# Expert attention: block-diagonal keys folded to half the columns and written by GpSimd

## The edit

`kblk` shrinks from 16 to 8 head columns: head h of rows 0 to 63 and head h + 8 of rows 64 to 127 share the columns of h. The scores of a batch row are then two matmuls of 64 rows and 256 columns, one for each half of the rows, into one PSUM bank each, where it was one matmul of 128 rows and 512 columns into one bank. A tile's scores thus fill both banks, and the matmuls of the next tile wait for this tile's subtraction, no longer for that of the tile before. The output product of tile n-4 moves ahead of the scores. GpSimd writes `kblk` as eight products of `kt` with a column of a 0/1 constant per half of the tokens (all 128 rows, 512 columns each), in place of sixteen transfers from SyncE; it does so between its loads of weights, in program order.

```diff
--- before.py
+++ after.py
@@ -47,7 +47,7 @@
     ("ident", 128), ("c128", 128), ("j128", 128), ("c96", 96), ("j96", 128), ("heads64", 128), ("headq", 64),
     ("c64", 64), ("j64", 64), ("ones", 128), ("before", 128), ("upto", 128),
     ("pair1", 128), ("pair2", 128), ("pair4", 128), ("pair8", 128), ("pair16", 128),
-    ("rank", 64),
+    ("rank", 64), ("own8", 8),
 ])
 VEC, N_VEC = columns([(n, 1) for n in (
     "x_g", "x_b", "l_g", "l_b", "qn_g", "kn_g", "bo0", "ffn_w", "alpha", "bq3", "bo3",
@@ -1762,14 +1762,17 @@
         kt = sb("kt", [128, TOK])
         k_ready, k_saved, k_spread = sem("k"), sem("ks"), [sem("kspread0"), sem("kspread1")]
 
-        def spread_keys(sp, e, h):
+        def spread_keys(pool, s_ready, e, h):
 
             k = slice(h * HALF, (h + 1) * HALF)
-
-            sp.wait_ge(k_saved, e * 2 + (h + 1))
-            for head in range(HS):
-                r = slice(head * DHS, (head + 1) * DHS)
-                sp.dma_start(kblk[r, head, k], kt[r, k]).then_inc(k_spread[h], 16)
+            pool.wait_ge(k_saved, e * 2 + (h + 1))
+            if e > 0:
+                pool.wait_ge(s_ready, e * NT + (4 * h + 4 - NT))
+            for g in range(HS // 2):
+                nc.gpsimd.tensor_scalar(kblk[:, g, k], kt[:, k], C("own8")[:, g:g + 1], None,
+                                        ALU.mult).then_inc(k_spread[h], 1)
+
+        KEYS = HS // 2
 
         by_group = vblk[:, :, :, :].rearrange("p j n (d g) -> p j n d g", g=4)
 
@@ -1797,7 +1800,9 @@
 
             h_ps, k_ps, centred_ps, var_ps = ips("qk_v"), ips("s"), ips("t_o"), ips("ot_y")
             bank = lambda pair, n: pair[:, n, :]
-            qk_ps, v_ps, s_ps = bank(h_ps, 0), bank(h_ps, 1), [bank(k_ps, 0), bank(k_ps, 1)]
+            qk_ps, v_ps = bank(h_ps, 0), bank(h_ps, 1)
+            by_heads = lambda t: t.rearrange("p (r h) k -> p r h k", r=2)
+            s_ps = k_ps[:, :, 0:HS // 2 * NQ].rearrange("p r (h k) -> p r h k", k=NQ)
             t_ps, o_ps, ot_ps, y_ps = bank(centred_ps, 0), bank(centred_ps, 1), bank(var_ps, 0), bank(var_ps, 1)
             l_ps = o_ps[:, 0:NT * EXPERTS].rearrange("p (t e) -> p t e", t=NT)
             h_ready, h_saved, l_ready, g_ready, g_saved = sem("h"), sem("hs"), sem("l"), sem("g"), sem("gs")
@@ -1862,25 +1867,30 @@
 
             @block.gpsimd
             def _(pool):
-                with pool.Fori(1, EXPERTS) as e:
+                def next_weights(e):
 
                     pool.wait_ge(k_saved, e * 2)
-                    nc.gpsimd.dma_start(w_k[:, :], dram["qkvo"][bass.ds(e, 1), :, 0:129]).then_inc(k_in, 16)
+                    nc.gpsimd.dma_start(w_k[:, :], dram["qkvo"][e, :, 0:129]).then_inc(k_in, 16)
+
+                def rest_of_weights(e):
 
                     pool.wait_ge(q_saved, e * 2)
                     pool.wait_ge(v_ready, e * 2)
-                    nc.gpsimd.dma_start(w_qv[:, :], dram["qkvo"][bass.ds(e, 1), :, 129:386]).then_inc(qv_in, 16)
+                    nc.gpsimd.dma_start(w_qv[:, :], dram["qkvo"][e, :, 129:386]).then_inc(qv_in, 16)
 
                     pool.wait_ge(wo_ready, e * 1)
-                    nc.gpsimd.dma_start(w_next[:, :], dram["qkvo"][bass.ds(e, 1), :, 386:515]).then_inc(next_in, 16)
+                    nc.gpsimd.dma_start(w_next[:, :], dram["qkvo"][e, :, 386:515]).then_inc(next_in, 16)
+
+                spread_keys(pool, s_ready, 0, 0)
+                spread_keys(pool, s_ready, 0, 1)
+                for e in range(1, EXPERTS):
+                    next_weights(e)
+                    spread_keys(pool, s_ready, e, 0)
+                    rest_of_weights(e)
+                    spread_keys(pool, s_ready, e, 1)
 
             @block.sync
             def _(sp):
-                spread_keys(sp, 0, 0)
-                spread_keys(sp, 0, 1)
-                with sp.Fori(1, EXPERTS) as e:
-                    for h in range(2):
-                        spread_keys(sp, e, h)
                 out = dram["out"].rearrange("(t p) d -> p t d", p=128)
                 for h in range(2):
 
@@ -1913,12 +1923,25 @@
                             t = n
                             if t % 4 == 0:
                                 pe.wait_ge(q_saved, e * 2 + (t // 4 + 1))
-                                pe.wait_ge(k_spread[t // 4 % 2], e * (16 * HS) + 16 * HS * (t // NT + 1))
-                            reach(pe, sub_ready, e * NT + (t - 1))
-                            for b in range(BT):
-                                at = t % NT * 128 + b * NQ
-                                mm = nc.tensor.matmul(s_ps[t % 2][b * NQ:(b + 1) * NQ, :], qt[:, at:at + NQ],
-                                                      kblk[:, :, at:at + NQ], start=True, stop=True)
+                                pe.wait_ge(k_spread[t // 4 % 2], e * KEYS + KEYS * (t // NT + 1))
+                            reach(pe, sub_ready, e * NT + t)
+                        if live(e, n - 4):
+                            t = n - 4
+                            if t % NT == 0:
+                                pe.wait_ge(wo_ready, e + (t // NT + 1))
+                            pe.wait_ge(ot_saved, e * NT + (t + 1))
+
+                            pe.wait_ge(acc_ready, e * NT + (t + 1))
+                            nc.tensor.matmul(y_ps[:, 0:128], ot[:, t % 2, :], w_o[:, 0:128],
+                                             start=True, stop=True).then_inc(y_ready, 1)
+                        if live(e, n):
+                            t = n
+                            for r in range(2):
+                                rows = slice(r * 64, (r + 1) * 64)
+                                for b in range(BT):
+                                    at = t % NT * 128 + b * NQ
+                                    mm = nc.tensor.matmul(s_ps[b * NQ:(b + 1) * NQ, r, :, :], qt[rows, at:at + NQ],
+                                                          kblk[rows, :, at:at + NQ], start=True, stop=True)
                             mm.then_inc(s_ready, 1)
                         if isinstance(e, int) and e < 0 and n == 8:
                             turn_gates()
@@ -1937,15 +1960,6 @@
                             pe.wait_ge(q_saved, e * 2 + 4)
                             nc.tensor.matmul(qk_ps[:, :], w_k[:, 0:128], half(S.xn, 0),
                                              start=True, stop=True).then_inc(k_ready, 1)
-                        if live(e, n - 4):
-                            t = n - 4
-                            if t % NT == 0:
-                                pe.wait_ge(wo_ready, e + (t // NT + 1))
-                            pe.wait_ge(ot_saved, e * NT + (t + 1))
-
-                            pe.wait_ge(acc_ready, e * NT + (t + 1))
-                            nc.tensor.matmul(y_ps[:, 0:128], ot[:, t % 2, :], w_o[:, 0:128],
-                                             start=True, stop=True).then_inc(y_ready, 1)
                         if live(e, n - 3):
                             t = n - 3
                             pe.wait_ge(on_ready, e * NT + (t + 1))
@@ -2036,12 +2050,12 @@
                         if n == 7 and second_keys(e):
                             act.wait_ge(k_ready, e * 2 + 4)
 
-                            reach(act, k_spread[1], e * (16 * HS) + 16 * HS)
+                            reach(act, k_spread[1], e * KEYS + KEYS)
                             nc.scalar.activation(half(kt, 1), qk_ps[:, :], ACT.Identity,
                                                  bias=w_k[:, 128:129]).then_inc(k_saved, 1)
                         if n == 11 and first_keys(e):
                             act.wait_ge(k_ready, e * 2 + 5)
-                            act.wait_ge(k_spread[0], e * (16 * HS) + 32 * HS)
+                            act.wait_ge(k_spread[0], e * KEYS + 2 * KEYS)
                             nc.scalar.activation(half(kt, 0), qk_ps[:, :], ACT.Identity,
                                                  bias=w_k[:, 128:129]).then_inc(k_saved, 1)
                         if live(e, n - 1):
@@ -2079,12 +2093,12 @@
                         if live(e, n):
                             t = n
                             dve.wait_ge(s_ready, e * NT + (t + 1))
-                            s = s_ps[t % 2][:, :].rearrange("p (h k) -> p h k", h=HS)
-                            nc.vector.tensor_reduce(nmax[:, t % 2, :], s, AX.X, ALU.max).then_inc(max_ready, 1)
+                            top = nmax[:, t % 2, :].rearrange("p (r h) -> p r h", r=2)
+                            nc.vector.tensor_reduce(top, s_ps, AX.X, ALU.max).then_inc(max_ready, 1)
                             dve.wait_ge(max_ready, e * NT + (t + 1))
                             reach(dve, t_ready, e * NT + (t - 1))
-                            nc.vector.tensor_tensor(p[:, t % 2, :, :], s,
-                                                    nmax[:, t % 2, :].unsqueeze(2).to_broadcast([128, HS, NQ]),
+                            nc.vector.tensor_tensor(by_heads(p[:, t % 2, :, :]), s_ps,
```

(4 more changed lines are left out.)

## The computation

```python
def expert_step(acc, params):
    qw, qb_, kw, kb_, vw, vb_, ow, ob_, g = params
    q = (x @ qw.T + qb_).reshape(B, S, H, Dh).transpose(0, 2, 1, 3)   # H = 16 heads of Dh = 8
    k = (x @ kw.T + kb_).reshape(B, S, H, Dh).transpose(0, 2, 1, 3)   # S = 32 tokens of a batch row
    v = (x @ vw.T + vb_).reshape(B, S, H, Dh).transpose(0, 2, 1, 3)
    scores = jnp.einsum('bhqd,bhkd->bhqk', q, k) * scale
    p = jax.nn.softmax(scores, axis=-1)
    o = jnp.einsum('bhqk,bhkd->bhqd', p, v)
    o = o.transpose(0, 2, 1, 3).reshape(B, S, E) @ ow.T + ob_
    return (acc + o * g[..., None], None)
out, _ = jax.lax.scan(expert_step, zeros, (qW, qb, kW, kb, vW, vb, oW, ob, gates))
```

## The kernel as it stood

| | |
|---|---|
| median of 3 runs | 828.15 us (820.15 to 830.98) |
| profiled execution | 820.53 us, its span 818.9 us |
| busy over the span | PE 87%, DVE 58%, ACT 47%, POOL 13% |
| window 640 to 790 us (experts) | PE busy 25.00 of every 25.00 us, granted clock 1.00 |
| the same, POOL | 1.07 to 1.61 us busy of 25 |
| issue of `w_qv` by POOL | at 655.55, 683.09, 710.62 us, and so on |
| issue of `w_qv`, time of the instruction | 538 ns |

### One profiled run, no edit

The page is one execution under the profiler, slowest core; times in us unless marked ns, Lnnn a source line. Parts: engine busy times, 40 slices in busy tenths (PEclk is TensorE's granted clock), DMA queues, the critical chain, the costliest instruction groups (busy, mean ns, idle before and its releaser), DMA issues. The chain is left out here.

```text
span 818.9 us, 16882 instructions
## 1 busy us (share of the span) xinstructions
PE 714.0 (87%) x6024; PEld 436.0 (53%) x6024; DVE 472.9 (58%) x1234; ACT 388.9 (47%) x961; POOL 103.9 (13%) x126
## 2 busy tenths in 40 slices
PE   4679998879998679999986865978799999999997
PEld 1245664666775545755652423942455555555554
DVE  1988953355655225443443438543567777777876
ACT  3557874326555433122223342033456667676764
POOL 0223341011222100000000002920000000000000
PEclk9868999899999979999999968899899999999999
DMA  8900000000000079110000000000101111111110
GB/s 252 343 11 1 2 2 2 0 1 1 1 1 1 0 197 202 42 54 27 27 0 0 2 2 1 1 14 0 27 20 31 26 29 32 29 25 30 32 22 28
DMA packets 10276, 31.10 MB, mean 38 GB/s; under 512 B 3089, under 2 KB 5137, under 8 KB 9105
## 3 DMA queue, kind: packets, MB, share of 16 engines
q1 hardware_dynamic: 9330, 28.34, 13.4%
q0 software_dynamic: 896, 2.11, 1.0%
HBM read 25.72 MB, written 0.52 MB: 32 GB/s over the span
## 5 line engine op out<-in xcount | busy, mean ns | idle before, releaser
L1190 ACT ACTIVATE f2b_sil<-f2b_g_ps 128x512 f32<-128x512 f32 (+1 forms) x48 | 28.6, 596 | 94.5 <-PE f2b_u_ps L1170 94.5
L2083 DVE TENSOR_REDUCE e5d_nmax<-e5d_s_ps 128x16 f32<-128x512 f32 x64 | 44.3, 691 | 43.7 <-PE e5d_s_ps L1920 43.0
L1920 PE MATMUL e5d_s_ps<-kblk,e5d_qt 128*32 128x512 f32 x512 | 68.3, 605 | 0.0
L1211 DVE TENSOR_TENSOR f2b_hid<-f2b_sil,f2b_u_ps 128x512 f32<-128x512 f32 (+1 forms) x48 | 32.8, 686 | 53.9 <-ACT f2b_sil L1190 53.9
L2029 ACT ACTIVATE e5d_p<-e5d_p 128x512 f32<-128x512 f32 x64 | 40.3, 630 | 32.7 <-DVE e5d_p L2086 32.7
L1169 PE MATMUL f2b_g_ps<-f_xr,f_gu_w 128*128 128x512 f32 (+1 forms) x96 | 50.2, 604 | 1.1 <-DVE f2b_hid L1211 1.1
L1170 PE MATMUL f2b_u_ps<-f_xr,f_gu_w 128*128 128x512 f32 (+1 forms) x96 | 49.8, 601 | 0.0
L1963 PE MATMUL e5d_t_o_ps<-vblk,e5d_pt 128*32 128x36 f32 x2048 | 47.1, 247 | 0.3 <-ACT e5d_pt L2051 0.2
L1178 PEld LDWEIGHTS f2b_d_ps<-f_down_w,f2b_hid 128*128 128x128 f32 (+1 forms) x384 | 44.1, 191 | 4.0 <-issue 4.0
L2086 DVE TENSOR_TENSOR e5d_p<-e5d_s_ps,e5d_nmax 128x512 f32<-128x512 f32 x64 | 44.3, 692 | 3.3
L1947 PEld LDWEIGHTS e5d_ot_y_ps<-e5d_w_o,e5d_ot 128*128 128x128 f32 x128 | 20.1, 188 | 47.0 <-issue 46.2
(11 more groups left out here) (395 smaller groups left out, 1467.0 us busy)
## 6 DMA issues: line engine op xcount, KB each, us to landing
ytm<-in_y_tm SPq DMA_DIRECT2D x8, 873.0 KB, 22.3
wd<-in_wd SPq DMA_DIRECT2D x1, 5120.0 KB, 35.1
kblk<-e_kt SPq DMA_DIRECT2D x256, 16.0 KB
yT<-in_y_t SPq DMA_DIRECT2D x1, 3084.0 KB
f_gu_w<-in_gate_up SPq DMA_DIRECT2D x8, 352.0 KB, 3.0
f_down_w<-in_down SPq DMA_DIRECT2D x8, 192.0 KB, 3.0
wts<-in_wts SPq DMA_DIRECT2D x1, 1433.0 KB, 11.8
w_qv<-in_qkvo POOLq DMA_DIRECT2D x8, 128.5 KB, 2.6
```

Source lines behind the costliest of these rows:

```text
L1920: mm = nc.tensor.matmul(s_ps[t % 2][b * NQ:(b + 1) * NQ, :], qt[:, at:at + NQ], kblk[:, :, at:at + NQ], start=True, stop=True)
L2083: nc.vector.tensor_reduce(nmax[:, t % 2, :], s, AX.X, ALU.max).then_inc(max_ready, 1)
```

## Forecast, written ahead of the run

The prediction took TensorE, without a gap in the expert stage, as the bound, newly stalled by the late `w_qv` load. It summed 828 + 21 us of stalls, less some 3 at the stage's ends, to 846 us, range 833 to 870.

## Measured

The kernel now needs 14.7% more time.

| | before | after |
|---|---|---|
| median | 824.16 us (820.15 to 830.98, 4 runs) | 940.86 us (935.44 to 948.72, 4 runs) |
| ratio | | 1.147, 95% interval 1.142 to 1.153 |
| span of the profiled execution | 818.9 us | 934.3 us |
| distance of two `w_qv` issues (one expert) | 27.54 us | 44.50 us |
| POOL busy | 103.9 us | 294.9 us |

The change made the kernel 14.7% slower. The ratio is taken over the fast executions alone and lies above the quotient of the two medians, 1.142, which take in the slower ones. Seven expert periods of 17.0 us more are 119 us; the medians differ by 117 us, the two profiled spans by 115 us.

What follows compares the result with a forecast made beforehand.

Steps and rivals of the forecast that it cites:

- `w_qv` as the binding load: Expert stage: `w_qv` issued behind eight products, so TensorE stalls about 3 us for each of seven experts, 21 us in all.
- in case a product cost 1.05 us or more: Alternative case on GpSimd: with products this dear, both key halves bind and 875 us follow; no chance of its own given.
- The price of a product: GpSimd's product in the key spread: 0.55 to 0.6 us each, taken from a one-input operation of 4112 columns in 3.64 us.
- the prediction's own sum: Wait for `w_qv`: 4.6 + 0.5 + 2.6 + 0.2 = 7.9 us where 4.3 stood; whole kernel 828 + 21 less some 3, 846 us.
- The fold gives nothing: Scores on TensorE: up to 0.5 us a round could go, but a quarter to half a microsecond per expert is left.
- The reason given: Scores fill both banks and wait for this round's subtraction: 3.5 us subtraction to subtraction where TensorE would need 2.3.
- The transfers removed were off the path: Key transfers from SyncE: claimed to be off the path; no gain was counted for removing them.

## Looking back

### Why the kernel became slower, and where the prediction went wrong

The change folded the block-diagonal keys to half their columns, let GpSimd write them as eight products per key half in place of transfers, and left GpSimd's weight loads behind those products in program order. The kernel went from 824.16 to 940.86 us. It had been predicted at 846 us, 833 to 870.

**The main cause is that the weight loads stand behind the products on GpSimd.** An expert's 16 products take two times 12.3 us, which its 27.5 us period can hold. But `w_qv` was issued only behind the eight products that follow the keys of round 11, 12.4 us after these keys were written, and TensorE, two rounds on, waited 9.4 us for it; `w_k` was issued behind the next eight products, for another 3.8 us. With only the issue order changed, and the products as they were, the kernel took 825.59 us, 1.007 times the kernel before: of the 14.7% lost, 0.7% was left. The direction and this mechanism were predicted, for `w_qv` as the binding load and for both loads in case a product cost 1.05 us or more.

**The price of a product was mis-sized, and this is the step that failed.** The prediction took 0.55 to 0.6 us from the only one-input operation with a scalar in the trace, 4112 columns in 3.64 us, so 4.6 us for eight products. A product took 1.56 us, 2.8 times the lower figure, and eight took 12.3 us. With these in place of the 4.6 us, the prediction's own sum gives about 902 us (an estimate: 828 + 7 x 11 - 3). That row was an instruction with two operations (add, then multiply); the product has one. Measured side by side on 512 columns, the one-operation product took 1566 ns, a two-operation form 620 ns on float32 and on 8-bit data alike, a copy 608 ns and a two-input product with the column spread out 1042 ns. With nothing changed but a second multiplication by 1.0, the product took 691 ns and the kernel 864.54 us. So 76 of the 117 us hang on that form. They are no share beside that of the issue order but lie inside it: the price makes a stall only where a load stands behind the products. A constant in place of the column saved only 0.07 us. The trace had warned of 1.38 us for a two-input product; the prediction used the low row for the sum and gave 875 us, outside its range, for a price of 1.05 us or more.

**Two terms were left out of the sum.** One is the wait for `w_k`: it was kept for the case of a dear product, and came to 23.3 us over six experts. The other is the clock after a stall; the prediction counted a wait as its own length. In the kernel with the second multiplication, where the product was near the predicted price and `w_k` never waited for, the waits for `w_qv` were 3.3 us each, as the prediction had them, 23.3 us in all. Yet it took 44 us more than the kernel before in the same set of runs. TensorE idled 3.3 us for `w_qv` and resumed at a granted clock of 0.50, 1.2 GHz: a pair of query matmuls took 2.07 us instead of 1.12, and the stretch to the next scores 4.98 us instead of 2.61. Over the seven experts these stretches cost 14.7 us. In the changed kernel both stalls of an expert paid this: 4.29 against 2.61 us behind `w_qv`, and 4.37 against 2.89 us from the key matmul that waited for `w_k` to the next scores. The account of its period is then 9.4 + 3.8 us of waits and 1.7 + 1.5 us of half clock, 16.4 of the 17.0 us that it grew. The Trainium skill, "TensorE: Matmul & The Clock Gate", section "Part 1: The HAM clock gate (the "warmup" mystery)", lists 1.2 GHz as the clock of an idle array. The changed kernel's trace agrees: over the 6 us in which a wait of 9.39 us for `w_qv` ended, the granted clock was 0.50.

**The fold gives nothing, which was predicted nearly right.** A quarter to half a microsecond per expert was to be left of a possible 4. With folded scores and transfers alone the kernel took 821.8 us, a ratio of 1.000 (0.995 to 1.005), and an expert 27.59 us against 27.54. The scores did fall from 1.07 to 0.66 us, since the two row halves run together. The reason given, a wait for this tile's subtraction instead of the last one's, is half of what the trace shows: the output product, now ahead of the scores, also waits for VectorE's accumulation, so that a plain round became longer, 2.98 us against 2.78. How much of this is the new place of the output product was not tested.

**The transfers removed were off the path**, as predicted: before the change TensorE was busy in every one of the 150 us looked at, and with the transfers put back and the fold kept it waited for the keys once in the whole stage, 0.7 us.

### What to carry to other kernels

Before work is put on an idle engine, list what that engine issues later in its program, and when each load is needed; here moving the issues ahead of the work took the loss from 14.7% to 0.7%, with the work as dear as before. Price an operation by a row of the same form, operations and all, and when rows disagree by a factor of two, let the range hold both. When a wait is put into an engine that was full, add the half-clock stretch behind it to the wait; here it was 1.0 to 2.4 us a stall, and not less behind the shorter waits for `w_qv`.

### What the runs showed of the hardware

- GpSimd on 128 rows and 512 columns: a copy 608 ns, two operations with constants 620 ns, two with a column factor 691 ns, a two-input product with a spread column 1042 ns, a single multiplication 1558 to 1566 ns with a column and 1485 ns with a constant. Over 256 columns the single multiplication took 919 ns. Why the shorter form is the dearer one stays open.
- Eight float32 matmuls of 64 rows, 32 columns of weights and 256 moving columns, on two row halves and four column groups, took 0.66 us together; four of 128 rows and 512 columns took 1.07 us.
- A wait of TensorE of 3.3 us was enough for the work behind it to start at a granted clock of 0.50. From the query matmul to the next scores it then took 4.02 to 4.99 us behind waits of 3.2 to 3.4 us, 4.06 to 4.99 us behind 5.2 to 5.5 us and 3.97 to 4.99 us behind 8.6 to 10.1 us (the changed kernel and the one with a constant as the factor), against 2.61 us without a wait.
- GpSimd busy 142 of 150 us with these products did not slow VectorE: its reduction, which reads PSUM, took 691 ns beside idle and beside busy GpSimd.
